# Parked gate loads issued by ScalarE, output-weight sums in 42 jobs, two of four weight combinations in one instruction

## The chip, the cores and the metric

The kernel runs on one Trainium2 chip, on all 8 of its cores. Each core takes 2048 of the 16384 tokens and does the whole layer for them with full weights; the cores exchange nothing. The metric is device microseconds of the slowest core.

## The reference

```python
x = _layernorm(x + _L0_attn_ref(x, ...))     # u @ W_b_rank @ W_b_state, butterfly, @ W_c_rank @ W_c_model, + D*u
x = _layernorm(x + _L0_ffn_ref(x, ...))

def bit_linear(x, w, b):
    gamma_x = jnp.clip(jnp.max(jnp.abs(x), axis=-1, keepdims=True), 1e-05, None)
    scale_x = 127.0 / gamma_x
    x_dq = jnp.clip(jnp.round(x * scale_x), -128.0, 127.0) / scale_x
    gamma_w = jnp.clip(jnp.mean(jnp.abs(w)), 1e-05, None)
    w_dq = jnp.clip(jnp.round(w / gamma_w), -1.0, 1.0) * gamma_w
    return jnp.einsum('bsd,hd->bsh', x_dq, w_dq) + b
gate = jax.nn.silu(bit_linear(x, gate_w, gate_b))
val = bit_linear(x, val_w, val_b)
out = bit_linear(gate * val, out_w, out_b)
```

Tokens 16384, model width 2048, hidden width 8192. Each weight matrix needs the mean of its absolute values (a sum over all of it) before any of it can be rounded to -1, 0 or 1.

## The kernel before

**Stages.** A first stage (to about 374 us) does the state layer and the first norm, rounds the activations to `X` (bf16, held on the chip), and sums the gate weights. Then come 128 *jobs*, j = 0 to 127, each the product of one 128-row tile of gate or value weights with all 2048 tokens: 64 matmuls of 512 columns into one of two PSUM sets (`pA` for even j, `pB` for odd j), L703. Last, from about 2182 us, an output stage multiplies the hidden values with the output weights in 4 groups of 7 products (a Strassen-like scheme that needs 7 combinations of four blocks), L739, and ends in the second norm.

**Order of the jobs.** Value weights cannot be rounded until they have been summed, so the first 28 jobs (NA = 28) are gates 0 to 27, which are *parked* in DRAM (`sg_scr`). Jobs 28 to 111 are 28 triples: gate 28+k (kept in `sg[0]`), value 28+k, and value k, which takes its parked gate k from `sg[1]`, a buffer that shares its memory with the tile `park` and appears under that name in the profile. Jobs 112 to 127 are pairs of gate and value.

**What each engine does for a job.** SP issues the loads and stores, in the order written in its loop over j, and each one waits there until its buffer is free. ScalarE rounds the weights of job j+3 (`round_w`, L1196), then applies silu to a gate, or takes the absolute value of a finished value tile (L1288). DVE clips the weights of job j+2 (`clip_w`, L886), waits for PE's job j, evicts it from PSUM (L952 for a gate, L958 for a value, each counting up `v_ev`), and for a value multiplies it with its gate (L967, counting up `v_h`) and folds the previous tile into a running maximum (`take_max`, L927). PE waits, before job j, for the eviction of job j-2 and for clipped weights.

**The output weights** ride along: 64 tiles of 128x2048 f32 come once to be summed by ScalarE (`sum_ow`, L1201), and a second time to be rounded by ScalarE (`round_ow`, L1209) and clipped by DVE to fp8 (`clip_ow`, L896). Every two clipped tiles, `combine_ow` makes the four differences T1 to T4 of the blocks B11, B12, B21, B22 (L905, with drains between those that depend on each other), and SP stores seven blocks. The list `OW_AT` says at which job each tile is taken: sums over 50 jobs from job 28 on, rounding from job OWQ = 78 to job 122. At job OWQ, PE adds up the partial sums (L684) and waits for DVE's threshold. There are two buffers `os`. A load for summing waits for the sum of the tile before the last; a load for rounding waits until DVE has clipped the tile before the last (L452).

**SP's order in its loop for job j:** stores of output-weight blocks, store of a parked gate, store of a value tile (`store_h`), load of the weights of job j+7, loads of the value weights to be summed, loads of output-weight tiles for job j+1, and last, where job j is the gate of a triple, `load_sg` (L487 of the profile), the load of the parked gate that the job after next wants. For k of 1 and more `load_sg` waits until value tile k-1 is done.

**Output stage.** `make` builds S1 to S4 of the hidden values, of which S3 is a difference of two f16 blocks of 128x2048 (L1067).

Of the kernel before, what the change touches and what calls it, by code (L numbers as in the profile page):

```python
# [14 lines left out]
ALU = mybir.AluOpType  # L15
# [8 lines left out]
NH = 64  # L24
NJ = 2 * NH
NA = 28
# [17 lines left out]
G_, V_ = 0, 1  # L44
# [4 lines left out]
JOBS = [(G_, i) for i in range(NA)]  # L49
# [4 lines left out]
VORDER = [i for m, i in JOBS if m == V_]  # L54
# [1 line left out]
for _q in range(NH):  # L56
    VAL_AT[_q * (NVA - 1) // NH].append(_q)
OWS = NA
OWQ = OWS + 50
OW_AT = [[] for _ in range(NJ + 1)]  # L60
for _q in range(NH):
    OW_AT[OWS + _q * 49 // NH].append(_q)
    OW_AT[OWQ + _q * (NJ - 5 - OWQ) // NH].append(NH + _q)


# [2 lines left out]
B11, B21, T2, T1, T3, B22, T4, B12 = range(8)  # L68
# [18 lines left out]
               S3=[(1, 1)], S4=[(0, 1)], A22=[(1, 0)])  # L87
# [43 lines left out]
def raw_of(g, quad, kt):  # L131
    if g == 0:
        return NRAW[0, quad, kt // 4]
    return NRAW[g, int(quad[2]), kt // 2]
# [18 lines left out]
def build_program(debug=False):  # L153
# [24 lines left out]
    sg_scr = nc.dram_tensor("sg_scr", [NA, 128, TOK], F32, kind=scr_kind).ap()  # L178
# [57 lines left out]
    def second(name, shape, dt=F32):  # L236
        return ph2.enter_context(nc.sbuf_tensor(name, shape, dt))

    wq = [second("wq%d" % i, [128, NK, 128], BF16) for i in range(NWQ)]
    oqb = [second("oqb%d" % i, [128, 8, 1024], FP8) for i in range(2)]  # L240
    sg = [second("sg0", [128, TOK]), park]
# [42 lines left out]
    def sem(name):  # L284
        return ctx.enter_context(nc.semaphore(name))

    def sems(name, n):
        return [sem("%s%d" % (name, i)) for i in range(n)]
# [7 lines left out]
    d_sg = sem("d_sg")  # L296
    st_sg = sems("st_sg", 2)
# [26 lines left out]
    v_h = sem("v_h")  # L324
# [73 lines left out]
    def sp(e):  # L398
# [42 lines left out]
        def load_w(j):  # L441
            e.wait_ge(v_wq, j - NWS + 1)
            e.dma_start(wst[j % NWS][:, :], w_src(j)
                        ).then_inc(d_w[j % NWS], 16)

        def load_os(n):

            if n >= 2:
                if n - 2 < NH:
                    e.wait_ge(a_oa, n - 1)  # L450
                else:
                    e.wait_ge(v_oq, n - 2 - NH + 1)  # L452
            row = n if n < NH else ow_row(n - NH)
            e.dma_start(os_[n % 2][:, :], ow_h[row, :, :]
                        ).then_inc(d_os[n % 2], 16)

        def store_oq(b):

            e.wait_ge(v_ot, b + 1)
            e.dma_start(  # L460
                oq_scr[b].rearrange("p q d -> p (q d)"),
                oqb[b % 2][:, 0:NPR, :].rearrange("p q d -> p (q d)")
            ).then_inc(st_oq[b % 2], 16)

        def store_h(v):
            e.wait_ge(v_h, v + 1)
            e.dma_start(h_scr[VORDER[v], :, :], hb[v % 2][:, :]
                        ).then_inc(st_h[v % 2], 16)

        def load_vs(q):  # L470
            if q >= 4:
                e.wait_ge(a_vabs, q - 3)
            e.dma_start(vst[q % 4][:, :], vw_h[q, :, :]
                        ).then_inc(d_vs[q % 4], 16)

        def store_sg(i):
            e.wait_ge(a_silu, i + 1)
            e.dma_start(sg_scr[i, :, :], sg[i % 2][:, :]
                        ).then_inc(st_sg[i % 2], 16)

        def load_sg(k):
            if k == 0:
                e.wait_ge(st_sg[0], 16 * (NA // 2))
                e.wait_ge(st_sg[1], 16 * (NA // 2))
            else:
                e.wait_ge(v_h, VORDER.index(k - 1) + 1)
            e.dma_start(sg[1][:, :], sg_scr[k, :, :]).then_inc(d_sg, 16)  # L487

        def load_x1(s):
            if s >= NZ:  # L490
# [31 lines left out]
        for j in range(NJ):  # L522
            for n in OW_AT[j - 1] if j else ():
                if n > NH and n % 2 == 1:
                    store_oq(oq_due)
                    oq_due += 1
            if 1 <= j <= NA:
                store_sg(j - 1)
            if j >= NA and JOBS[j - 1][0] == V_:
                store_h(v_due)  # L530
                v_due += 1
            if j + 7 < NJ:
                load_w(j + 7)
            for q in VAL_AT[j + 1] if j + 1 < NJ else ():
                load_vs(q)
            if j == OWS - 2:
                e.wait_ge(a_vabs, NH)
            for n in OW_AT[j + 1]:
                load_os(n)
            if j >= NA and JOBS[j][0] == G_ and JOBS[j][1] < 2 * NA:  # L540
                load_sg(JOBS[j][1] - NA)
            if j == NJ - 2:
                e.wait_ge(v_ot, NH // 2)
                load_ow(0)
                load_ow(1)
                load_ow(2)
# [28 lines left out]
    def pe(e):  # L575
# [96 lines left out]
        for j in range(NJ):  # L672
            ps = pset[j % 2]
            e.wait_ge(v_wq, j + 1)
            if j == NVA:
# [4 lines left out]
                e.wait_ge(v_thv, 1)  # L680
            elif j == OWQ:
                e.wait_ge(v_toto, 1)
# [65 lines left out]
    def dve(e):  # L748
# [153 lines left out]
        def combine_ow(b):  # L902

            def minus(out, x, y):
                return e.tensor_tensor(  # L905
                    oqb[b % 2][:, out, :], oqb[b % 2][:, x, :],
                    oqb[b % 2][:, y, :], ALU.subtract, saturate=False)

            e.drain()  # L909
            minus(T1, B12, B11)  # L910
            minus(T3, B22, B12)
            e.drain()
            minus(T2, B22, T1)
            e.drain()
            minus(T4, B21, T2).then_inc(v_ot, 1)

        def out_w_sums():
# [3 lines left out]
            e.wait_ge(p_toto, 1)  # L921
            threshold(C_TO, pset[OWQ % 2][:, 0:1])
            e.engine_nop().then_inc(v_tho, 1)
# [9 lines left out]
        for j in range(NJ):  # L933
            mat, i = JOBS[j]
# [3 lines left out]
            if j == NVA - 1:  # L938
                value_sums()
            if j == OWQ - 1:  # L940
                out_w_sums()
# [4 lines left out]
            if mat == G_:  # L946
                b = i % 2 if i < NA else 0
# [105 lines left out]
        def make(step):  # L1053
            g, what, i = step
            if what not in SUMMED:
                scale_h(NRAW[step] - 1)
                return
            at = HOME[g]
            one, other, op = {"S1": ("A21", "A22", ALU.add),
                              "S2": ("S1", "A11", ALU.subtract),  # L1060
                              "S3": ("A11", "A21", ALU.subtract),
                              "S4": ("A12", "S2", ALU.subtract)}[what]
            e.wait_ge(a_hq, max(raw_of(g, q, 8 * i + 7)
                                for q in (one, other) if q[0] == "A"))
            k = slice(8 * i, 8 * i + 8)
            e.drain()
            e.tensor_tensor(hq[at[what]][:, k, :], hq[at[one]][:, k, :],  # L1067
                            hq[at[other]][:, k, :], op
                            ).then_inc(v_sum4, 1)
# [85 lines left out]
    def act(e):  # L1155
# [101 lines left out]
        for j in range(NJ):  # L1257
            if j + 3 < NJ:
                round_w(j + 3)
            mat, i = JOBS[j]  # L1260
            if mat == G_:
                b = i % 2 if i < NA else 0
                e.wait_ge(v_ev, j + 1)
                e.activation(sg[b][:, :], sg[b][:, :], AF.Silu,  # L1264
                             bias=gbc[:, i:i + 1], scale=col(C_TG)
                             ).then_inc(a_silu, 1)
            elif j == NJ - 1:
                for b in range(2):
                    e.wait_ge(st_oq[b], 16 * (NH // 4))
                e.wait_ge(v_wq, NJ - 2)  # L1270
                for r in range(2 * NHS - 1):
                    load_hs(r)
                e.wait_ge(v_max, v)
                for n in range(4):
                    if n < 3:
                        e.wait_ge(v_lasth, n + 1)
                    else:
                        e.wait_ge(v_h, NH)
                    if n == 3:
                        round_h(0)  # L1280
                    t = slice(n * 512, (n + 1) * 512)
                    e.activation(habs[:, t], hb[v % 2][:, t], AF.Abs
                                 ).then_inc(a_lastabs, 1)
            else:
                e.wait_ge(v_h, v + 1)
                if v >= 1:
                    e.wait_ge(v_max, v)
                e.activation(habs[:, :], hb[v % 2][:, :], AF.Abs  # L1288
                             ).then_inc(a_habs, 1)
                v += 1  # L1290
            for q in VAL_AT[j]:
                e.wait_ge(d_vs[q % 4], slot_count(q, 4))
                e.activation(vst[q % 4][:, :], vst[q % 4][:, :], AF.Abs,
                             accum_out=acc_w[1][:, q:q + 1]
                             ).then_inc(a_vabs, 1)
            for n in OW_AT[j]:
                if n < NH:
                    sum_ow(n)
                else:
                    round_ow(n)  # L1300
# [111 lines left out]
```

## Time and profile before

| | |
|---|---|
| median of 3 runs | 3024.24 us |
| shortest run | 3022.69 us |
| profiled execution | 3021.32 us, span of its slowest core 3019.8 us |
| cores of the profiled execution | 2984.0 to 3019.8 us |
| PE busy | 2817.3 us, 93% of the span |
| DVE busy | 1474.0 us, 49% |
| ScalarE (ACT) busy | 1260.2 us, 42% |
| DMA | 809.85 MB, mean 268 GB/s |

The longest of the three runs, 3485.73 us, was disturbed and says nothing of the kernel. The page of the profile gives one execution: busy time by engine, the span in 40 slices, the chain of work that ended last, the costliest groups of instructions, and the DMA issues. The trace answers questions about one stretch, engine, line or tile. "Idle before" is time in which the engine did nothing just ahead of the instruction, with what released it. DVEq, SPq and ACTq are the instruction streams of these engines apart from computing, such as the issuing of a DMA. Matmul times overlap, so the distance between two starts is the measure, not the length.

### The profile page before, as it was taken

To read this page: it belongs to the slowest core of one execution; us is meant where nothing else is said; L and a number is where in the kernel's file an instruction comes from. 1 tells how busy PE (TensorE), PEld (TensorE's weight loads), DVE (VectorE), ACT (ScalarE), POOL (GpSimd) and SP (SyncE) were. 2 spreads that over 40 slices of the span, in tenths; PEclk is the share of its full clock that TensorE was granted. 3 is DMA by queue.
4 is the path that set the end of the run, shared out by engine and by line. 5 is a ranking of instruction groups with operands and counts; after the bars stand their busy time and mean duration, and the time that the engine had idled before them with its cause. 6 is when DMAs were issued, how large, how long until landed. Compare 5 with 4: busy or idle time off the path is not lost.

```text
span 3019.8 us, 32575 instructions; the slowest of 8 cores (2984.0 to 3019.8 us)
## 1 busy us (share of the span) xinstructions
PE 2817.3 (93%) x12583; PEld 1292.6 (43%) x12748; DVE 1474.0 (49%) x1182; ACT 1260.2 (42%) x1094; POOL 72.5 (2%) x20
## 2 busy tenths in 40 slices
PE   6778499999999999999999999999988989999998
PEld 3334244444444444444444444444443434444443
DVE  4455422222344444444578786888536444343421
ACT  3666556666444454444344444455222412312201
POOL 0222200000000000000000000000000000000000
PEclk7777599999999999999999999999998999999999
DMA  7999689999577777677589887998498997988954
GB/s 241 310 314 314 216 281 324 331 332 335 196 277 254 253 241 256 250 260 246 195 298 310 277 295 265 302 300 303 145 288 251 287 300 250 287 264 260 293 174 153
DMA packets 246856, 809.85 MB, mean 268 GB/s; under 512 B 14128, under 2 KB 145520, under 8 KB 174320
## 3 DMA queue, kind: packets, MB, share of 16 engines
q1 hardware_dynamic: 203696, 740.65, 74.3%
q10 hardware_dynamic: 43008, 67.12, 7.2%
q8 instruction: 102, 1.67, 0.2%
q14 instruction: 50, 0.41, 0.1%
HBM read 648.33 MB, written 159.38 MB: 267 GB/s over the span
## 4 chain that ended last, share of the span: by engine, by line
PE 60%; DMA 25%; DVE 6%; issue 3%; DVEq 2%; ACT 2%; SPq 1%; POOL 0%; ACTq 0%; POOLq 0%
PE pB L703 18%; PE pA L703 18%; PE pB L739 11%; PE pA L739 10%; DMA wst<-gw 6%; DMA os<-ow 4%; DMA park<-sg_scr 2%; DMA hb<-vw 2%; DMA wst<-h_scr 2%; DMA os<-oq_scr 2%; DMA sg_scr<-sg 2%; DMA sg_scr<-park 2%; DMA os<-vw 2%; DVEq L909 1%; PE pB L596 1%
## 5 line engine op out<-in xcount | busy, mean ns | idle before, releaser
L703 PE MATMUL pB<-X,wq 128*128 128x512 bf16 x4012 | 896.5, 381 | 13.2 <-DVE sg L952 6.2
L703 PE MATMUL pA<-X,wq 128*128 128x512 bf16 x4015 | 892.2, 380 | 13.3 <-DVE wq L886 5.1
L703 PEld LDWEIGHTS pB<-X,wq 128*128 128x128 bf16 x4096 | 402.5, 98 | 496.5 <-issue 18.7
L703 PEld LDWEIGHTS pA<-X,wq 128*128 128x128 bf16 x4096 | 400.7, 98 | 494.6 <-issue 13.9
L739 PE MATMUL pB<-os,hq 128*128 128x512 fp8e4 x1216 | 270.3, 383 | 20.6 <-DMA os<-oq_scr 10.9
L1288 ACT ACTIVATE habs<-hb 128x2048 f32<-128x2048 f32 x63 | 120.3, 1910 | 399.9 <-DVE hmax L927 216.3
L739 PE MATMUL pA<-os,hq 128*128 128x512 fp8e4 x1184 | 263.9, 383 | 10.1 <-DMA os<-oq_scr 5.7
L1196 ACT ACTIVATE wst<-wst,cols 128x2048 int32<-128x2048 f32 x128 | 254.3, 1989 | 19.6 <-DVEq L867 17.7
L1246 ACT ACTIVATE hq<-wst 128x512 f16<-128x512 int32 x192 | 108.9, 622 | 347.9 <-DVE wst L1048 347.7
L1048 DVE TENSOR_TENSOR wst<-wst,park 128x1024 int32<-128x1024 f32 x124 | 149.0, 1223 | 198.8 <-DMA wst<-h_scr 198.1
L1209 ACT ACTIVATE os<-os,cols 128x2048 int32<-128x2048 f32 x64 | 128.1, 2004 | 264.6 <-DMA os<-ow 264.6
L739 PEld LDWEIGHTS pB<-os,hq 128*128 128x128 f16 x1216 | 119.6, 99 | 167.9 <-issue 27.5
L952 DVE TENSOR_TENSOR sg<-pA,srow 128x2048 f32<-128x2048 f32 x36 | 82.4, 2290 | 215.8 <-PE pA L703 114.1
L739 PEld LDWEIGHTS pA<-os,hq 128*128 128x128 f16 x1184 | 116.5, 99 | 153.7 <-issue 17.5
L958 DVE TENSOR_TENSOR hb<-pB,srow 128x2048 f32<-128x2048 f32 x35 | 80.1, 2290 | 159.9 <-PE pB L703 158.4
L905 DVE TENSOR_TENSOR oqb<-oqb 128x1024 fp8e4<-128x1024 fp8e4 x128 | 154.0, 1224 | 7.7
L886 DVE TENSOR_SCALAR wq<-wst 128x2048 bf16<-128x2048 int32 x128 | 156.1, 1220 | 1.8 <-ACT wst L1196 1.7
L1169 ACT ACTIVATE wst<-wst 128x2048 f32<-128x2048 f32 x60 | 114.5, 1908 | 100.4 <-DMA wst<-gw 100.4
L1264 ACT ACTIVATE sg<-sg,gbc,cols 128x2048 f32<-128x2048 f32 x50 | 104.7, 2093 | 99.6 <-DVE sg L952 99.5
L927 DVE TENSOR_TENSOR hmax<-hmax,habs 128x2048 f32<-128x2048 f32 x63 | 143.8, 2283 | 0.0
L739 PE MATMUL pA<-owb,hq 128*128 128x512 fp8e4 x608 | 136.8, 384 | 4.2 <-DMA owb<-oq_scr 4.2
L958 DVE TENSOR_TENSOR hb<-pA,srow 128x2048 f32<-128x2048 f32 x28 | 64.1, 2290 | 141.7 <-PE pA L703 141.7
(141 smaller groups left out, 1887.4 us busy)
## 6 DMA issues: line engine op xcount, KB each, us to landing
os<-ow SPq DMA_DIRECT2D x128, 1024.0 KB, 9.7
wst<-gw SPq DMA_DIRECT2D x124, 1024.0 KB, 13.0
os<-oq_scr SPq DMA_DIRECT2D x75, 1024.0 KB, 9.0
wst<-vw SPq DMA_DIRECT2D x64, 1024.0 KB, 9.2
h_scr<-hb SPq DMA_DIRECT2D x64, 1024.0 KB, 10.3
wst<-h_scr ACTq DMA_DIRECT2D x124, 512.0 KB, 8.1
owb<-oq_scr SPq DMA_DIRECT2D x37, 1024.0 KB, 7.9
os<-vw SPq DMA_DIRECT2D x32, 1024.0 KB, 16.9
```

Source lines behind the costliest of these rows:

```text
L703: mm = e.matmul(ps[:, n * 512:(n + 1) * 512], wq[j % NWQ][:, k, :], X[:, k, n * 512:(n + 1) * 512], start=(k == 0), stop=(k == NK - 1))
L739: mm = e.matmul(ps[:, at:at + 512], a[:, kt, t * 128:(t + 1) * 128], owb[w % NOW][:, k, n * 512:(n + 1) * 512], start=fresh and kt == 0, s ...
L886: e.tensor_scalar(wq[j % NWQ][:, :, :].rearrange("p k h -> p (k h)"), wst[j % NWS][:, :].bitcast(I32), 1.0, -1.0, ALU.min, ALU.max).then_i ...
L905: return e.tensor_tensor(oqb[b % 2][:, out, :], oqb[b % 2][:, x, :], oqb[b % 2][:, y, :], ALU.subtract, saturate=False)
L927: e.tensor_tensor(hmax[:, :], hmax[:, :], habs[:, :], ALU.max).then_inc(v_max, 1)
L958: e.tensor_tensor(h[:, :], ps[:, :], srow[:, :], ALU.mult).then_inc(v_ev, 1)
L1048: e.tensor_tensor(x.bitcast(I32), x, shrow[:, t0:t0 + nt].unsqueeze(1) .to_broadcast([128, 1024 // nt, nt]), ALU.mult).then_inc(v_hs, 1)
L1169: e.activation(x[:, :] if j < NH - NWS else junk[:, :], x[:, :], AF.Abs, accum_out=acc_w[0][:, j:j + 1]).then_inc(a_abs, 1)
L1196: e.activation(wst[j % NWS][:, :].bitcast(I32), wst[j % NWS][:, :], AF.Identity, scale=col(inv)).then_inc(a_wq, 1)
L1209: e.activation(os_[n % 2][:, :].bitcast(I32), os_[n % 2][:, :], AF.Identity, scale=col(C_TOI)).then_inc(a_oq, 1)
L1246: op = e.activation(hq[HOME[g]["A%d%d" % (n + 1, part)]] [:, 2 * i:2 * i + 2, :], x[:, :, n * 256:(n + 1) * 256], AF.Copy)
L1288: e.activation(habs[:, :], hb[v % 2][:, :], AF.Abs).then_inc(a_habs, 1)
```

## The change

Four edits.

- The load of parked gate 0 stays on SP (`load_sg0`). The loads of gates 1 to 27 leave SP and are issued by ScalarE, each just after it has seen that the value tile before (which read the same buffer) is done, and ahead of the absolute value of that tile.
- The output weights are summed over 42 jobs from job 28 on, and OWQ becomes 70, so the rounding is spread over jobs 70 to 122.
- In `combine_ow`, T1 = B12 - B11 and T3, now B12 - B22, are one instruction of 128x2048 elements, with B12 read twice and B11 and B22 taken with a stride. T3 has the other sign.
- S3 of the hidden values changes its sign too (A21 - A11), so the product of the two is the same.

```diff
--- before.py
+++ after.py
@@ -56,10 +56,10 @@
 for _q in range(NH):
     VAL_AT[_q * (NVA - 1) // NH].append(_q)
 OWS = NA
-OWQ = OWS + 50
+OWQ = OWS + 42
 OW_AT = [[] for _ in range(NJ + 1)]
 for _q in range(NH):
-    OW_AT[OWS + _q * 49 // NH].append(_q)
+    OW_AT[OWS + _q * 41 // NH].append(_q)
     OW_AT[OWQ + _q * (NJ - 5 - OWQ) // NH].append(NH + _q)
 
 
@@ -478,13 +478,10 @@
             e.dma_start(sg_scr[i, :, :], sg[i % 2][:, :]
                         ).then_inc(st_sg[i % 2], 16)
 
-        def load_sg(k):
-            if k == 0:
-                e.wait_ge(st_sg[0], 16 * (NA // 2))
-                e.wait_ge(st_sg[1], 16 * (NA // 2))
-            else:
-                e.wait_ge(v_h, VORDER.index(k - 1) + 1)
-            e.dma_start(sg[1][:, :], sg_scr[k, :, :]).then_inc(d_sg, 16)
+        def load_sg0():
+            e.wait_ge(st_sg[0], 16 * (NA // 2))
+            e.wait_ge(st_sg[1], 16 * (NA // 2))
+            e.dma_start(sg[1][:, :], sg_scr[0, :, :]).then_inc(d_sg, 16)
 
         def load_x1(s):
             if s >= NZ:
@@ -537,8 +534,8 @@
                 e.wait_ge(a_vabs, NH)
             for n in OW_AT[j + 1]:
                 load_os(n)
-            if j >= NA and JOBS[j][0] == G_ and JOBS[j][1] < 2 * NA:
-                load_sg(JOBS[j][1] - NA)
+            if j == NA:
+                load_sg0()
             if j == NJ - 2:
                 e.wait_ge(v_ot, NH // 2)
                 load_ow(0)
@@ -907,8 +904,11 @@
                     oqb[b % 2][:, y, :], ALU.subtract, saturate=False)
 
             e.drain()
-            minus(T1, B12, B11)
-            minus(T3, B22, B12)
+            e.tensor_tensor(
+                oqb[b % 2][:, T1:T3 + 1, :],
+                oqb[b % 2][:, B12:B12 + 1, :].to_broadcast([128, 2, 1024]),
+                oqb[b % 2][:, B11:B22 + 1:B22 - B11, :], ALU.subtract,
+                saturate=False)
             e.drain()
             minus(T2, B22, T1)
             e.drain()
@@ -1058,7 +1058,7 @@
             at = HOME[g]
             one, other, op = {"S1": ("A21", "A22", ALU.add),
                               "S2": ("S1", "A11", ALU.subtract),
-                              "S3": ("A11", "A21", ALU.subtract),
+                              "S3": ("A21", "A11", ALU.subtract),
                               "S4": ("A12", "S2", ALU.subtract)}[what]
             e.wait_ge(a_hq, max(raw_of(g, q, 8 * i + 7)
                                 for q in (one, other) if q[0] == "A"))
@@ -1283,6 +1283,9 @@
                                  ).then_inc(a_lastabs, 1)
             else:
                 e.wait_ge(v_h, v + 1)
+                if i + 1 < NA:
+                    e.dma_start(sg[1][:, :], sg_scr[i + 1, :, :]
+                                ).then_inc(d_sg, 16)
                 if v >= 1:
                     e.wait_ge(v_max, v)
                 e.activation(habs[:, :], hb[v % 2][:, :], AF.Abs
```

## Rows read from the trace of the kernel before

**Rows 1.** Spans of the cores: span in us and mean granted clock of TensorE

```profile
...
core 0: 3019.8 us, clock 0.951
...
core 3: 3012.8 us, clock 0.953
...
```

**Rows 2.** Timeline of PE, core 0: start, length in us, tiles [idle before, releaser]

```profile
...
1468.51 13.97 PE L703 MATMUL pA<-X,wq 128*128 128x512 bf16 x62 [1.08 <-DVEq L923]
1482.32 13.98 PE L703 MATMUL pB<-X,wq 128*128 128x512 bf16 x63
1496.13 13.98 PE L703 MATMUL pA<-X,wq 128*128 128x512 bf16 x63
...
1802.14 13.97 PE L703 MATMUL pA<-X,wq 128*128 128x512 bf16 x63 [1.96 <-DVE sg L952]
...
1849.92 16.14 PE L703 MATMUL pB<-X,wq 128*128 128x512 bf16 x63 [6.18 <-DVE sg L952]
...
1894.44 13.97 PE L703 MATMUL pA<-X,wq 128*128 128x512 bf16 x63 [0.75 <-DVE sg L952]
...
2020.78 13.97 PE L703 MATMUL pB<-X,wq 128*128 128x512 bf16 x62 [1.86 <-DVE hb L958]
...
2170.97 0.63 PE L662 MATMUL pA<-idf_s,hmax 128*128 128x128 f32 x4 [3.27 <-DVE hmax L1009]
...
```

**Rows 3.** Timeline of PE, core 3: job 78 and the turn in job 127

```profile
...
1453.31 13.97 PE L703 MATMUL pA<-X,wq 128*128 128x512 bf16 x64 [1.04 <-DVEq L923]
...
2152.43 1.09 PE L662 MATMUL pA<-idf_s,hmax 128*128 128x128 f32 x4 [4.63 <-DVE hmax L1009]
...
```

**Rows 4.** Busy time by stretch, core 0: length, then each engine, clock, DMA share, GB/s

```profile
...
780.00:1467.00 687.00, 683.68 (x3122) 311.44 (x3184) 314.18 (x164) 315.11 (x228) 0.00 (x0) 1.00 0.72 251
...
1700.00:1741.44 41.44, 41.23 (x190) 18.78 (x192) 34.23 (x23) 16.91 (x10) 0.00 (x0) 1.00 0.84 278
...
```

**Rows 5.** Gate loads issued from 1480 to 2000 us: who waited; landing

```profile
...
  DVE hb L967: 64.2, 11
...
DMA to landing us min/median/max: 12.2/13.7/20.7
```

**Rows 6.** Timeline of DVE, core 0: two gate waits and the clip between

```profile
...
1787.91 2.35 DVE L967 SCALAR_TENSOR_TENSOR hb<-hb,vbc,park 128x2048 f32<-128x2048 f32 x1 [9.13 <-DMA park<-sg_scr]
...
1817.21 1.22 DVE L896 TENSOR_SCALAR oqb<-os 128x2048 fp8e4<-128x2048 int32 x1
...
1819.48 2.28 DVE L958 TENSOR_TENSOR hb<-pA,srow 128x2048 f32<-128x2048 f32 x1
1834.56 2.35 DVE L967 SCALAR_TENSOR_TENSOR hb<-hb,vbc,park 128x2048 f32<-128x2048 f32 x1 [12.80 <-DMA park<-sg_scr]
...
1847.49 2.28 DVE L952 TENSOR_TENSOR sg<-pB,srow 128x2048 f32<-128x2048 f32 x1
...
```

**Rows 7.** Timeline of SP's issues, core 0

```profile
...
1813.44 5.39 SPq L454 DMA_DIRECT2D os<-ow  x2
1818.92 0.65 SPq L487 DMA_DIRECT2D park<-sg_scr  x1
...
```

**Rows 8.** Gate loads issued from 790 to 1460 us: landing (no wait stands there)

```profile
...
DMA to landing us min/median/max: 7.0/11.8/14.9
```

**Rows 9.** Loads issued by ScalarE: length of the issue in ns, min/median/max

```profile
...
L1227 ACTq DMA_DIRECT2D wst<-h_scr x124: 366/366/1492, 2164.6 to 2821.6; - x124
...
```

**Rows 10.** Groups of instructions: count | busy us, mean ns of one | idle before

```profile
...
L905 DVE TENSOR_TENSOR oqb<-oqb 128x1024 fp8e4<-128x1024 fp8e4 x128 | 154.0, 1224 | 7.7
...
L927 DVE TENSOR_TENSOR hmax<-hmax,habs 128x2048 f32<-128x2048 f32 x63 | 143.8, 2283 | 0.0
...
L1067 DVE TENSOR_TENSOR hq<-hq 128x2048 f16<-128x2048 f16 x64 | 78.4, 1225 | 11.5 <-ACT hq L1239 5.2 <-issue 0.9
...
```

**Rows 11.** Busy time by stretch, core 0, PE alone: the output stage

```profile
...
2200.00:3019.00 819.00, 770.86 (x3526) 0.97 0.82 256
...
```

**Rows 12.** Groups of the output weights' sum, rounding and clip

```profile
...
L1209 ACT ACTIVATE os<-os,cols 128x2048 int32<-128x2048 f32 x64 | 128.1, 2004 | 264.6 <-DMA os<-ow 264.6
L1201 ACT ACTIVATE os<-os 128x2048 f32<-128x2048 f32 x64 | 121.5, 1899 | 12.3 <-DMA os<-ow 12.1
...
L896 DVE TENSOR_SCALAR oqb<-os 128x2048 fp8e4<-128x2048 int32 x64 | 77.6, 1221 | 24.9 <-ACT os L1209 24.9
...
```

## The prediction

> **What bounds the kernel now.** I read the cores first: the metric is the slowest core, core 0 at 3019.8 us, with core 3 at 3012.8 [rows 1]. The program took 3021.3 us in the profiled execution, 1.5 us around that span and 2.9 us under the median of 3024.24. My sum is made on the profiled execution and then carried to the median by that 2.9 us.
>
> The page has PE busy for 93% of the span, so I ask only where PE loses time. In the timeline of PE one job (64 matmuls of 512 columns) takes 13.81 us, the distance between two starts [rows 2]. From job 78 on (start 1468.51) to the turn of the maxima inside job 127 (2170.97 less its own wait of 3.27, so 2167.70) lie 699.2 us. That is 49 jobs and 40 of 64 matmuls, 49.625 x 13.81 = 685.5 us of work. **Core 0 loses 13.7 us here.** 10.8 us of it are the four waits shown, 1.96, 6.18, 0.75 and 1.86, all on an eviction by DVE (L952, L958). 2.2 us more is the job behind the longest wait: 16.14 instead of 13.98, at a granted clock that falls after the idle time. The same sum on core 3 is 694.5 - 685.5 = 9.0 us [rows 3]; the other six lie between. Ahead of job 78, from job 28 on, PE was busy 683.68 of 687 us [rows 4]: nothing is to be had there.
>
> Why is DVE late? In three jobs (41.44 us) of the late stretch it is busy 34.23 us [rows 4]. On top come the waits for the parked gate: 11 waits, 64.2 us, 5.8 us for each three jobs [rows 5]. 34.2 + 5.8 = 40.0 of 41.44: DVE is full, and any bunching reaches PE. The timeline of DVE shows one case [rows 6]. The product in pA is evicted by 1821.8, then DVE stands 12.80 us for the gate, and everything behind it slips: the next eviction, of a job that ended near 1829.9 (one job before PE wants the buffer back), begins at 1847.49. PE wants pB at 1849.92 - 6.18 = 1843.74 and gets it at 1849.92.
>
> Why is the gate late? Not by the transfer alone. SP issues in order [rows 7]. Its two out-weight loads ahead of the gate load (5.39 us for the pair) wait until DVE has clipped what lies in their buffers, done at 1818.4 [rows 6]. So the gate load leaves at 1818.92, 2.9 us before DVE wants it, and lands about 15.6 us later. The buffer had been free since 1790.3, when the value tile three jobs earlier was done (start 1787.91, 2.35 long) [rows 6]. In the earlier stretch the same loads land in a median of 11.8 us [rows 8] and DVE never waits for one, because SP is blocked there by ScalarE's quick sums only.
>
> **The change, part by part.**
> *Gate load on ScalarE.* The load of gate k+1 is issued as soon as ScalarE sees value tile k done, one period of three jobs ahead of its use. In the case above that moves it from 1818.92 to about 1790, a lead of some 31 us against 2.9. The late loads took 12.2 to 20.7 us to land [rows 5], so 10 us remain even with the longest. I take all 64.2 us of DVE waits as gone. Cost on ScalarE: the nearest row, another load issued by ScalarE, is 0.37 us typical and 1.49 at most [rows 9], times 27. It stands ahead of the absolute value of the tile, which then waits for DVE's running maximum of 2.28 us [rows 10], so that hides it; without that cover it is 27 x 0.37 = 10 us spread over 82 jobs, on an engine busy 315.1 of 687 us [rows 4]. Behind it on ScalarE are the rounding of the weights and of the out weights; none moves by more than that. SP is rid of 27 issues of some 0.4 us. Removing the load from SP changes no other order on it. Gain on PE: bounded by nothing and by the whole loss of 9.0 to 13.7 us.
>
> The Trainium skill's page DMA: Bandwidth & Descriptors (Issuing engines are not separate DMA queues) speaks against this part: loads issued from another engine run on the same 16 DMA engines, and only the issuing sequencer's time is saved. If the lateness were transfer time, the sum would be zero by that rule. The rows put it on the sequencer, which sits behind the clipped buffers, so by them the rule allows the gain.
>
> *Sums in 42 jobs.* The 64 sums are made in jobs 28 to 68 and the 64 rounded tiles spread over jobs 70 to 122 instead of 78 to 122. The late load on DVE falls from 64/45 = 1.42 tiles a job to 64/53 = 1.21. A tile costs one clip and two combinations of 1.22 us each [rows 10], 3.67 us: a period of three jobs goes from 4.27 x 3.67 = 15.7 us to 3.62 x 3.67 = 13.3, so 2.4 us less. DVE then has 41.4 - 34.2 + 2.4 = 9.6 us spare where it had 1.4. In the earlier stretch the sums go from 1.28 to 1.52 a job. ScalarE was busy 315.1 of 687 us there [rows 4], 6.3 us a job; a sum is 1.9 us [rows 12], so 0.5 us more, hidden in 7 us of room. DMA share there is 0.72, and a quarter of a 1 MB tile more per job makes about 0.77. The stop for the threshold moves from job 78 to job 70 at the same length. Sum on PE: nothing by itself; it is the reserve that makes the first part safe.
>
> *One instruction for two combinations.* 32 pairs of 128x1024 at 1224 ns become 32 of 128x2048. Bounds: 1225 ns, a subtraction of 2048 f16 elements, and 2 x 1224 = 2448. I take 2283, the row of the same size without packing (L927), since fp8 at 1024 already costs 1224, the rate of that row and not of the f16 one [rows 10]. So 2448 - 2283 = 165 ns, times 32 = 5 us of DVE, hidden behind PE now that DVE has room; with DVE full as before it would give PE at most that. Swapping the operands of S3 is the same instruction: nothing.
>
> *Sum.* Loss removed: 13.7 us on core 0. Not all is kept. The output stage behind the jobs takes 819 us with PE busy 770.9 of it on core 0 [rows 11], its gaps mostly transfers, and these differ between cores. If every core keeps its own output stage, core 0 ends at 3006.1, core 3 at 3003.8, core 0 still last, a gain of 13.7. If the longest output stage falls on any core, the gain goes to the average loss. I take 11.5 us, between 9.0 and 13.7: 3021.3 - 11.5 = 3009.8, at the median 3012.7, and I say **3012.5 us**, 0.4% less than before.
>
> **The rivals.**
> (A) *Stalls go only in part.* The out-weight loads keep the two-deep cycle load, round, clip: ScalarE waited 264.6 us for them and DVE 24.9 us for ScalarE [rows 12]. Jobs with two tiles still exist (11 of 53, before 19 of 45), and the moved load now shares the DMA engines with them. For it: those waits of ScalarE are 4.1 us a tile. Against: 24.9 us is little over a third of the gate's 64.2, and with 9.6 us spare in each three jobs DVE makes such a wait good before the next. Half the stall stays: about 3018 to 3020.
> (B) *The output stage takes it back.* Cores come closer together in it, with DMA busy 0.82 of the time. PE's gaps in it are 819 - 770.9 = 48 us on core 0 [rows 11]; if they grow by a quarter, the gain is gone. Then 3022 to 3025, no change. The same time results if the gate waits were not the cause of DVE's lateness, against which the row of 12.80 us speaks.
> (C) *Slower: the sums stall PE.* The cycle of the two out-weight buffers, now at 1.52 tiles a job, makes ScalarE late with rounding weights in jobs 28 to 69, and PE waits for weights. If that costs what 1.42 a job cost on the late stretch (up to 13.7 us), and the late gain fails, the time is 3024 + 12 = 3036. It decides from the point where ScalarE's waits pass its 7 us of room a job; before, they were 12.1 us over all 64 sums [rows 12], against 264.6 in rounding, because sums need no clip by DVE. So unlikely.
>
> **How the numbers follow.** Forecast 0.60 (3004 to 3016), A 0.19, B 0.15, C 0.06. The range of 8 in 10 reaches into A and B: 3004 to 3024. The lower end is the full 13.7 us and 5 us of DVE time given to PE. Two per cent, about what a measurement of this kernel can tell from no change, is 60 us; the whole loss of PE in the touched stretch is 13.7. So faster by more than that 0.01, within 0.97, slower 0.02.
>
> **What would show it.** Right: no DVE wait on park<-sg_scr; the gate loads on ScalarE's queue, landing well ahead of use; no PE wait on L952 or L958 between jobs 70 and 127 and that stretch at its 13.81 us a job; L905 with 64 instructions at 1.22 and 32 of about 2.28 us on their own line; PE still without a gap in jobs 28 to 69. Wrong: gate waits gone but PE still waiting on evictions (A); the job stage 9 to 14 us shorter and the span not (B); ScalarE's waits on os<-ow in the sums above some 40 us, or PE waiting for L886 (C); the combination near 2.45 us.

## The result, and the profile after

The changed kernel takes 3012.68 us in the median against 3025.07 of the kernel before, measured beside it: ratio 0.9959 with a 95% interval of 0.9941 to 0.9977. It is 12.4 us faster, and the interval reaches from 7 to 18 us. That is no change by the mark of 2%, but clear of the measurement. The forecast was 3012.5 us in 3004 to 3024. Some executions of every kernel were disturbed; the ratios leave them out, the medians do not.

The profiled execution took 3011.2 us, 10.1 less than that of before. The last core is now core 4, no longer core 0 [rows 1]:

```profile
core 0: 2984.9 us, clock 0.956
...
core 4: 3009.6 us, clock 0.952
```

The timeline of PE on core 4, as in [rows 2]: job 70 (the new place of the threshold) and the turn of the maxima in job 127. No row between the two has any idle time ahead of it.

```profile
1350.64 13.97 PE L700 MATMUL pA<-X,wq 128*128 128x512 bf16 x64 [0.75 <-DVEq L923]
...
2151.72 1.09 PE L659 MATMUL pA<-idf_s,hmax 128*128 128x128 f32 x4 [4.93 <-DVE hmax L1009]
```

From 1350.64 to 2151.72 - 4.93 = 2146.79 lie 796.2 us for 57 jobs and 40 of 64 matmuls, which at 13.81 us a job are 795.8. PE loses 0.4 us, where it lost 9.0 to 13.7 from job 78 on [rows 2, 3]. No core shows a wait for an eviction there. The groups of instructions say the same: of the waits for DVE in [rows 2] only 0.2 us is left of L952 (it lies before job 27), and the combinations have split into two lines:

```profile
L700 PE MATMUL pA<-X,wq 128*128 128x512 bf16 x4096 | 896.3, 380 | 5.7 <-DVE wq L883 4.8 <-DVEq L923 0.7 <-DVE sg L952 0.2
...
L902 DVE TENSOR_TENSOR oqb<-oqb 128x1024 fp8e4<-128x1024 fp8e4 x64 | 78.4, 1225 | 4.8
L893 DVE TENSOR_SCALAR oqb<-os 128x2048 fp8e4<-128x2048 int32 x64 | 77.5, 1219 | 1.5 <-ACT os L1209 1.5
L907 DVE TENSOR_TENSOR oqb<-oqb 128x2048 fp8e4<-128x2048 fp8e4 x32 | 73.3, 2292 | 3.6 <-issue 0.9
L967 DVE SCALAR_TENSOR_TENSOR hb<-hb,vbc,park 128x2048 f32<-128x2048 f32 x28 | 65.8, 2351 | 2.9 <-issue 0.4
```

Read the right end of each row against [rows 5, 10, 12]: no wait for the gate (64.2 us before), 1.5 us for ScalarE ahead of the clip (24.9 before), and the combined instruction takes 2292 ns. The gate loads, by line, with the length of the issue and the time to landing:

```profile
L1287 ACTq DMA_DIRECT2D park<-sg_scr x27: 326/326/352, 816.0 to 1894.5; - x27
...
DMA to landing us min/median/max: 5.3/7.6/11.6
```

Busy time by stretch, core 4, columns as in [rows 4]: the stretch of the sums, and the one of the rounding.

```profile
780.00:1333.00 553.00, 553.00 (x2564) 250.69 (x2563) 255.48 (x132) 275.41 (x206) 0.00 (x0) 1.00 0.82 273
1350.00:1833.00 483.00, 482.36 (x2235) 218.74 (x2236) 367.02 (x219) 214.08 (x110) 0.00 (x0) 1.00 0.83 277
```

PE is busy 553.0 of 553 us while the sums run at 1.52 tiles a job: they cost nothing.

### The profile page after: what moved, and what is told of

It reads as the page before. It is cut to its first block, busy times and chain, and to the rows that moved or that the text cites. A ratio compares the mean times of both kernels' runs of the same rounds, so it can differ in the third digit from the quotient of the medians.

```text
span 3009.6 us, 32681 instructions; the slowest of 8 cores (2981.8 to 3009.6 us)
## 1 busy us (share of the span) xinstructions
PE 2826.3 (94%) x12748; PEld 1292.9 (43%) x12748; DVE 1472.2 (49%) x1150; ACT 1260.1 (42%) x1094; POOL 72.5 (2%) x20
## 4 chain that ended last, share of the span: by engine, by line
PE 72%; DMA 19%; DVE 3%; issue 2%; ACT 1%; SPq 1%; DVEq 0%; ACTq 0%; POOL 0%; POOLq 0%
PE pA L700 25%; PE pB L700 25%; PE pB L736 10%; PE pA L736 9%; DMA wst<-gw 5%; DMA wst<-h_scr 3%; DMA hb<-vw 2%; DMA os<-oq_scr 2%; DMA sg_scr<-sg 2%; DMA sg_scr<-park 2%; DMA os<-vw 2%; PE pB L593 1%; PE pA L615 1%; DMA owb<-oq_scr 1%; DVE cols L802 0%
## 5 line engine op out<-in xcount | busy, mean ns | idle before, releaser
L952 DVE TENSOR_TENSOR sg<-pA,srow 128x2048 f32<-128x2048 f32 x36 | 82.4, 2290 | 239.6 <-PE pA L700 133.0
L958 DVE TENSOR_TENSOR hb<-pB,srow 128x2048 f32<-128x2048 f32 x35 | 80.2, 2292 | 198.2 <-PE pB L700 197.9
L958 DVE TENSOR_TENSOR hb<-pA,srow 128x2048 f32<-128x2048 f32 x28 | 64.2, 2292 | 156.5 <-PE pA L700 156.5
L736 PE MATMUL pB<-owb,hq 128*128 128x512 fp8e4 x576 | 128.9, 383 | 3.6 <-DMA owb<-oq_scr 3.6
## 6 DMA issues: line engine op xcount, KB each, us to landing
h_scr<-hb SPq DMA_DIRECT2D x64, 1024.0 KB, 10.8
```

The source lines that it names most:

```text
L736: mm = e.matmul(ps[:, at:at + 512], a[:, kt, t * 128:(t + 1) * 128], owb[w % NOW][:, k, n * 512:(n + 1) * 512], start=fresh and kt == 0, s ...
L958: e.tensor_tensor(h[:, :], ps[:, :], srow[:, :], ALU.mult).then_inc(v_ev, 1)
```

## The experiments

They ran in two sets of four, the first four rows of the table in one and the other four in the second. Each set had a chip of its own, with runs of the kernel before beside it. The kernel before took at least 3038.86 us in the first set and 3039.01 in the second, where the shortest run above is 3015.83. So only the ratios to the kernel before of the same set count, and the absolute times of the expectations do not carry over. The kernel before has no trace on these chips. A PE wait below is one for an eviction by DVE between the output weights' threshold and job 127; the kernel before has 5.4 to 10.8 us of them a core in its trace.

| run | edit | ratio (95% interval) | PE waits a core |
|---|---|---|---|
| e1_gate | gate loads on ScalarE alone | 0.9940 (0.9917 to 0.9962) | none |
| e2_jobs | sums in 42 jobs alone | 0.9949 (0.9929 to 0.9969) | 0 to 0.3 us |
| e3_comb | combined instruction alone | 0.9981 (0.9959 to 1.0002) | 5.4 to 11.0 us |
| e4_spfirst | gate load on SP, at the loop's head | 0.9941 (0.9916 to 0.9966) | none |
| e0_after | the changed kernel | 0.9945 (0.9925 to 0.9965) | none |
| e5_jobs_comb | the change without the gate edit | 0.9944 (0.9925 to 0.9963) | 0 to 0.5 us |
| e9_dense | the change, rounding in jobs 86 to 122 | 1.0009 (0.9992 to 1.0027) | 7.9 to 27.4 us |
| e8_na30 | the change with 30 parked gates | 0.9911 (0.9893 to 0.9929) | none |

**Gate loads on ScalarE alone.**

```diff
-            if j >= NA and JOBS[j][0] == G_ and JOBS[j][1] < 2 * NA:
-                load_sg(JOBS[j][1] - NA)
+            if j == NA:
+                load_sg0()
 ...
                 e.wait_ge(v_h, v + 1)
+                if i + 1 < NA:
+                    e.dma_start(sg[1][:, :], sg_scr[i + 1, :, :]
+                                ).then_inc(d_sg, 16)
```

> The kernel before with the first edit alone: gates 1 to 27 are loaded by ScalarE behind the value tile that frees the buffer; sums stay in 50 jobs, four combinations stay four instructions. Theory (the late gate is what fills DVE): no DVE wait on the gate, no or almost no PE wait on an eviction after job 78, 0.4% faster, about 3013 us, the whole gain of the change. Rival (the two-deep buffers of the output weights, or the load on DVE of 1.42 tiles a job, hold the stalls up): half the PE waits after job 78 stay, 5 to 7 us a core, 3018 to 3020 us.

Ratio 0.9940; the theory held. The waits of DVE on the slowest core from 1480 to 2180 us have no row for the gate, and the one for ScalarE's rounding has shrunk from 24.9 us [rows 12] although the rounding is as dense as before (0.9 to 5.0 us on seven cores, but 22.4 on core 1, which has no PE wait either; the kernel before has 15.5 to 30.5 a core):

```profile
DVE oqb L893 <- ACT os L1206: 3.1, 5, 1.1
```

So rival A, that the two-deep out-weight buffers hold the stalls up, is out at this density. The ratio is 18 us, with an interval of 12 to 25. The trace of the combined instruction alone, made on the same chip and with its stalls kept, shows 8 to 14 us lost on PE from job 78 to the turn. The interval reaches down to that; no run here says whether there is more.

**Sums in 42 jobs alone.**

```diff
-OWQ = OWS + 50
+OWQ = OWS + 42
-    OW_AT[OWS + _q * 49 // NH].append(_q)
+    OW_AT[OWS + _q * 41 // NH].append(_q)
```

> The kernel before with the second edit alone: sums in 42 jobs, rounding from job 70. Theory: the gate load stays behind the clipped buffers on SP, so gate waits stay and now begin at job 70, some 14 instead of 11; with 1.21 tiles a job each is shorter (4 us or less) and DVE has 2.4 us more room in three jobs. PE waits fall from 9 to 14 us a core to 0 to 5: 3014 to 3020 us. Rival (the density of DVE's work is the cause, the gate only shows it): PE waits all gone, 3013 us. Rival (sums at 1.52 tiles a job stall PE): PE waits for clipped weights in jobs 28 to 69, 3025 us or more.

Ratio 0.9949, and this I had not expected at that size. The gate waits are still there, 9.6 to 51.6 us a core, and PE does not wait. The waits on core 0 from 1340 to 2190 us (total, times, longest), and busy time by stretch:

```profile
DVE hb L967 <- DMA park<-sg_scr: 48.2, 13, 6.0
...
DVE oqb L896 <- ACT os L1209: 30.2, 10, 5.8
...
PE pA L703 <- DVE sg L952: 0.3, 1, 0.3
```

```profile
1400.00:1900.00 500.00, 499.71 (x2316) 226.44 (x2315) 380.78 (x248) 223.43 (x115) 0.00 (x0) 1.00 0.86 282
```

A late gate by itself costs nothing at this density. On core 0 the total of DVE's waits is 78.4 us where it was 89.1 [rows 5, 12], but the longest is 6.0 us where it was 12.8. The first rival, that density is the cause and the gate only shows it, forecast the time; but the run before it, with the same density as the kernel before and no gate wait, was as fast. Neither alone is the cause. Two readings are left: the sum of DVE's work and waits, or the length of the single wait. The squeezed rounding below tells them apart.

**The combined instruction alone.**

```diff
-            minus(T1, B12, B11)
-            minus(T3, B22, B12)
+            e.tensor_tensor(
+                oqb[b % 2][:, T1:T3 + 1, :],
+                oqb[b % 2][:, B12:B12 + 1, :].to_broadcast([128, 2, 1024]),
+                oqb[b % 2][:, B11:B22 + 1:B22 - B11, :], ALU.subtract,
+                saturate=False)
```

(with the swap of the operands of S3)

> The kernel before with the third edit alone: T1 and T3 in one instruction. Theory: 32 instructions of 2.29 us in place of 64 of 1.22 us, 5 us of DVE over the stage, of which PE gets some since DVE is full: 1 to 4 us, 3021 to 3024 us, within the noise. Rival (nothing reaches PE, or the strided and repeated operands cost more): 3025 us or more.

Ratio 0.9981, interval up to 1.0002: not told apart from nothing. The waits stay, and PE's are no shorter than in the kernel before. On the slowest core:

```profile
DVE hb L970 <- DMA park<-sg_scr: 64.9, 11, 11.4
...
PE pB L703 <- DVE sg L955: 6.2, 2, 4.0
```

**The gate load on SP, at the head of its loop.**

```diff
         for j in range(NJ):
+            if j > NA and JOBS[j][0] == G_ and JOBS[j][1] < 2 * NA:
+                load_sg(JOBS[j][1] - NA)
 ...
-            if j >= NA and JOBS[j][0] == G_ and JOBS[j][1] < 2 * NA:
-                load_sg(JOBS[j][1] - NA)
+            if j == NA:
+                load_sg(0)
```

> The kernel before, with the gate load still issued by SP but at the head of SP's loop for the gate job, ahead of the stores and of the output-weight loads, instead of at its end. Theory (what made the gate late is its place behind loads that wait for DVE's clips): the load leaves 10 us or more earlier, the gate waits fall from 64 us to under 10, and most of the gain of the change comes back, 3013 to 3016 us. Rival (ScalarE's own queue is what matters, because the transfer on SP's queue stands behind other transfers): landing stays at 13 us, gate waits of 30 us or more remain, 3020 us or more.

Ratio 0.9941, the same as with ScalarE. No DVE wait for a gate is left. Landing took a median of 12.6 us on the slowest core (loads issued from 1480 to 2180 us), little better than the 13.7 of [rows 5]:

```profile
DMA to landing us min/median/max: 10.2/12.6/15.8
```

What moved is the issue: on core 0 the first of these loads leaves 34 us after the start of job 78, and 48 in the kernel before. So it was the place in SP's order, and not the transfer. The edit moves the load ahead of SP's stores and weight loads too; that the out-weight loads are what held it is read from [rows 6, 7]. The engine that issues the load does not matter to the time.

**The changed kernel beside them.**

> The changed kernel itself, beside the others on the same chip. Theory: ratio 0.994 to 0.996 of the kernel before, no PE wait on an eviction between jobs 28 and 127, no more gain than the gate edit alone gave (0.994), because either edit alone already took the PE waits away.

Ratio 0.9945: no more than the gate edit gives alone, or the 42 jobs alone. The gains do not add, as each removes the same waits.

**The change without the gate edit.**

```diff
-            if j == NA:
-                load_sg0()
+            if j >= NA and JOBS[j][0] == G_ and JOBS[j][1] < 2 * NA:
+                load_sg(JOBS[j][1] - NA)
```

(and the load in ScalarE's stream taken out)

> The changed kernel with the gate loads put back on SP, at their old place: rounding from job 70 and the combined instruction stay. Theory now (DVE's time is what counts; either more room or no gate wait is enough): gate waits of 45 to 55 us stay on DVE, no PE wait on an eviction, same time as the changed kernel, 0.994 to 0.996. Rival (the gate edit gives time that the other edits do not): 0.2% or more slower than the changed kernel.

Ratio 0.9944, no difference from the changed kernel. Gate waits on the slowest core were 34.9 us in 12, less than the 45 to 55 expected (26.3 to 56.6 over the cores), with at most 0.5 us of PE waits on any core. With the rounding from job 70, the gate edit is worth nothing that can be measured.

**The rounding squeezed.**

```diff
-OWQ = OWS + 42
+OWQ = OWS + 58
-    OW_AT[OWS + _q * 41 // NH].append(_q)
+    OW_AT[OWS + _q * 57 // NH].append(_q)
```

> The changed kernel with the rounding squeezed into jobs 86 to 122 (1.73 tiles a job instead of 1.21; before it was 1.42) and the sums in 58 jobs. Gates still come from ScalarE. DVE's own work is then about 34.2 - 0.5 + 3.4 = 37 of 41.4 us in three jobs, with no gate wait. Theory (PE stalls when DVE's work and waits fill its time): if the only waits left are short, few or no PE waits, time within 0.1% of the changed kernel. Rival (the two out-weight buffers, load 10 us, rounding 2.0, clip 1.2, are the tighter limit: 16 us for two tiles at this density): DVE waits for ScalarE's rounding over 60 us in all, PE waits on evictions come back, 10 us or more.

Ratio 1.0009: the whole gain is gone, with not one gate wait; the rival held. Waits on the slowest core from 1580 to 2180 us, and busy time by stretch:

```profile
DVE oqb L893 <- ACT os L1209: 69.7, 33, 5.4
...
PE pB L700 <- DVE hb L958: 11.0, 5, 3.3
...
PE pA L700 <- DVE hb L958: 8.7, 5, 2.6
PE pB L700 <- DVE sg L952: 6.1, 3, 3.0
```

```profile
1600.00:2100.00 500.00, 472.46 (x2171) 211.47 (x2170) 415.81 (x255) 235.73 (x122) 0.00 (x0) 1.00 0.96 301
```

Another wait, that of the clips for ScalarE's rounding, which waits for the out-weight loads, takes the gate's place: 69.7 us for 64.2. None of these waits on core 2 is longer than 5.4 us, and PE waits 27.4 us there; the two kernels with rounding from job 70 and late gates have single waits of up to 6.3 us and PE waits of 0.5 at most. So it is not the length of one wait that decides.

**30 parked gates.** With PE free of waits from job 28 on, the largest wait left in the jobs is the one ahead of the value threshold in job 27. On core 4 of the changed kernel:

```profile
751.86 0.56 PE L675 MATMUL pB<-cols,ones 128*128 128x1 f32 x2 [7.77 <-DVE cols L868]
753.16 16.46 PE L700 MATMUL pB<-X,wq 128*128 128x512 bf16 x64 [0.74 <-DVEq L872]
```

```diff
-NA = 28
-NVA = 27
+NA = 30
+NVA = 29
```

> The changed kernel with 30 gates parked instead of 28, so that the value weights are summed over 29 jobs instead of 27; sums of the output weights in jobs 30 to 71, rounding from job 72. Theory: the wait of PE ahead of the value threshold (job 27; up to 8 us and a job at a lower clock behind it) is due to transfers, DMA being busy 0.99 there; with 7% less per job it nearly goes, 5 to 8 us off the changed kernel, ratio 0.991 to 0.993. Rival (two more gates stored and read, 4 MB more, in a stretch where DMA is the limit, or DVE fuller later): no gain or slower.

Ratio 0.9911 against 0.9945 of the changed kernel in the same set, medians 3019.5 and 3033.0 us. It beats both kernels, the changed one by some 10 us going by the ratios. PE's wait ahead of that threshold was 3.4 to 8.1 us a core in the changed kernel of that set and is none on six cores here, 1.7 at most, on core 0:

```profile
773.72 0.35 PE L675 MATMUL pB<-cols,ones 128*128 128x1 f32 x2 [1.68 <-DVE cols L868]
774.81 15.66 PE L700 MATMUL pB<-X,wq 128*128 128x512 bf16 x63 [0.74 <-DVEq L872]
```

The job behind the wait is shorter too: 16.46 us above (granted clock 0.84 from 753 to 769 us), 15.66 here, 13.97 on the other cores. From the start of job 0 to the first rounding job, PE of the changed kernel in that set loses 8.8 to 16.2 us a core against 13.81 a job, 13.5 in the mean; with 30 gates it loses 3.5 to 6.8, 4.5 in the mean. That is 9 us of the gain; the rest is within the intervals.

## Why the prediction was right, and where a step was not

*The loss on PE and where it lies:* right. 9.0 to 13.7 us lost from job 78 on, most of it waits for evictions; 0.4 us after. The slower job behind the longest wait is there too: the granted clock was 0.83 of full speed from 1848 to 1867 us on core 0, and 1.00 from 1866 to 1880.

*The gate is late by its place on SP, not by its transfer:* shown by the gate load at the head of SP's loop. Moving it earlier gives 0.9941 with the landing almost unchanged (12.6 us for 13.7). On the Trainium skill's page DMA: Bandwidth & Descriptors (Issuing engines are not separate DMA queues) another issuing engine saves the sequencer's time only. As to the kernel's time the runs agree: 0.9941 from SP and 0.9940 from ScalarE. As to the landing they do not: it is shorter from ScalarE, by the numbers of the last section, and there the measurement decides.

*"I take all 64.2 us of DVE waits as gone":* right. The term for the landing, 12.2 to 20.7 us, was too long: 5.3 to 11.6. That left more room and changed nothing.

*"Sum on PE: nothing by itself" for the 42 jobs:* **this step failed.** Alone it gives 0.9949, as much as the gate edit. I had priced it as 2.4 us of DVE room in three jobs, and never asked what PE does when that room is added to a DVE that is just full. The 2.4 us itself was nearly right: 33.6 us of work in three jobs with the gate edit alone, 31.5 with the 42 jobs alone, over the first 45 jobs of the rounding. When two edits clear the same bottleneck, it is wrong to price one as the cause and the other as its reserve. The sum stayed right since the loss on PE caps both.

*"DVE is full", 34.2 + 5.8 us of 41.44:* right in kind. The first term is 0.6 to 0.8 us too high, since it came from one window of three jobs, and the waits for ScalarE's rounding, 1.7 us in three jobs, were left out. So the sum is nearer 41 than the 40.0 taken, and DVE was fuller than forecast. The row for the long stretch of the kernel before, and that of the gate edit alone:

```profile
1468.00:1950.00 482.00, 470.29 (x2134) 213.44 (x2179) 373.54 (x245) 214.34 (x110) 0.00 (x0) 0.99 0.84 279
```

```profile
1480.00:1950.00 470.00, 470.00 (x2179) 213.10 (x2178) 381.56 (x252) 222.64 (x115) 0.00 (x0) 1.00 0.90 299
```

DVE's busy time over PE's, times 41.44, gives DVE's work in three jobs: 373.54/470.29 x 41.44 = 32.9 us, and 33.6. Both kernels give DVE the same instructions in these jobs. The lower figure does not mean less work: 245 DVE instructions stand against 252 in 34 jobs of PE each, so DVE has put some of it off by the end of the stretch. Aligned at job 78 it is the same: 32.4 to 32.8 us on the cores of the kernel before, 33.6 to 33.9 on those of the gate edit alone. Taken on to the end of job 122, the two are at 33.4 and 33.6. The same from the other rows above, with the gate waits and the waits for ScalarE's rounding spread over the periods of three jobs in which they can stand:

| kernel, core | work in three jobs | gate waits | waits for ScalarE | sum, of 41.44 | PE waits |
|---|---|---|---|---|---|
| after, 4 | 31.5 | 0 | 1.5/18 = 0.1 | 31.6 | 0 |
| gate edit alone, 5 | 33.6 | 0 | 3.1/15 = 0.2 | 33.8 | 0 |
| 42 jobs alone, 0 | 31.6 | 48.2/13 = 3.7 | 30.2/18 = 1.7 | 37.0 | 0.3 us |
| before, 0 | 32.9 | 64.2/11 = 5.8 | 24.9/15 = 1.7 | 40.4 | 10.8 us |
| squeezed, 2 | 36.5 | 0 | 69.7/12 = 5.8 | 42.3 | 27.4 us |

With the work that was put off (33.4 for 32.9), the kernel before comes to 40.9. The 42.3 is more than 41.44 because it is worked out for jobs without a PE wait, while three jobs took 43.9 us there with PE's waits (500/472.46 x 41.44); its stretch also leaves out the first jobs of the rounding, where DVE has little to clip yet (24.5 us of work in the first three). So the rows are no exact scale. The cleaner test is one stretch for all, from the first rounding job to job 111, over all eight cores of the ten traces. On the 56 cores where PE waits 0.5 us or less for an eviction, the sum of DVE's work and of these two waits is 31.5 to 37.0 us in three jobs. On the 24 where PE waits 4.1 us or more, it is 38.0 to 39.8, and that reads low by the work put off. These 24 are made of either kind of wait: the gate's (the kernel before, the combined instruction alone) or ScalarE's (squeezed). DVE's work and its waits count together, and not one of them.

*The combined instruction:* 2283 taken, 2292 ns measured; 2 x 1225 - 2292 = 158 ns, and 32 times that is 5.1 us of DVE. "At most that" on PE stands, unresolved within the interval.

*How much of it reaches the end:* taken as 11.5 us, measured 12.4 in the medians and 10.1 in the profiled execution. That the value is so near is luck as far as the profiled execution goes. Two rows show it: the start of job 28 on the last core before (core 0) and after (core 4).

```profile
776.48 13.98 PE L703 MATMUL pA<-X,wq 128*128 128x512 bf16 x62
```

```profile
769.46 13.98 PE L700 MATMUL pA<-X,wq 128*128 128x512 bf16 x64
```

The last core after is 7.0 us ahead before any edit can act, since everything up to there is the same in both. From there to the turn it gains 13.9 us more, the forecast's loss on PE. From the turn to its last instruction it takes 862.8 us where core 0 took 852.1, and gives 10.7 back. Over all cores this last part, from the point where PE is ready for the turn, was 842 to 867 us before and 851 to 867 after. That differs by more among cores than the gain, and how much of the 13.7 us is kept was chosen and not worked out.

*Rivals.* A was wrong at 1.21 and at 1.42 tiles a job, and its mechanism is real at 1.73. B: in the two profiled executions the mean of the eight cores from the turn to the end is 854 us before and 859 after, but on the chip of the first set it is 861 for the gate edit alone and 863 for the combined instruction alone, which kept its stalls. So no run shows that a loss goes with the gain; with one trace of each kernel, B is not ruled out for the 5 us. C: no PE wait during the sums; ScalarE's waits for the loads there were 23.4 us in all on core 4 after, where 40 was the mark. The DMA share was 0.82 there, where 0.77 was expected.

## What to carry to other kernels

An engine that works in order is overrun by the sum of its work and its waits. Before pricing an edit on one of them, add them up over a long stretch at whose end the engine has caught up, since work that it has put off is not in its busy time. Expect that any edit that takes enough off the sum gives the whole gain, and the second one nothing. A load at the end of an in-order issue list inherits every wait ahead of it; moving it up on the same queue was as good here as another queue. When the waits are gone from one stretch, look for the largest one that is left: here two numbers gave some 10 us more.

## What the runs showed that I had not expected

Gate loads issued by ScalarE land sooner than those issued by SP, with the same size. By DMA issues, ahead of the median time to landing in us, of the kernel with the gate edit alone and of the one with the load at the head of SP's loop:

```profile
park<-sg_scr ACTq DMA_DIRECT2D x27, 1024.0 KB, 7.1
```

```profile
park<-sg_scr SPq DMA_DIRECT2D x28, 1024.0 KB, 12.3
```

For the loads in the stretch of the rounding, the medians of the eight cores are 5.8 to 9.8 us from ScalarE and 11.6 to 13.6 from SP. Both are issued ahead of DVE's need, so it gives no time here. The Trainium skill's page DMA: Bandwidth & Descriptors (Queues, rings and completion order) says that each DMA engine goes round between the queue rows that have work. A load alone in ScalarE's row would then get a larger share than one that stands behind SP's others. The two numbers fit this; no run here tests it by itself. There is a rival: on core 0 the first of these loads leaves 19 us after the start of job 78 from ScalarE and 34 us after it from SP, so each has other transfers beside it.

And the order in which waits replace each other: with no gate wait at all, a rounding at 1.73 tiles a job brought 69.7 us of waits for another engine, and the time of the kernel before.
